# A third PSUM slot for the transposes of the attention probabilities

### What is the reference?

```python
xn = layernorm(x)                                  # (8, 2048, 1024)
q, k, v = split(einsum('bnd,ed->bne', xn, w_qkv))  # inner width 512, one head
sim = einsum('bid,bjd->bij', q, k) * 512 ** -0.5   # causal mask
attn = softmax(sim)
s = einsum('bnd,od->bno', attn @ v, w_out) + b_out
g = silu(ffn(xn))      # h = silu(xn @ wg.T) * (xn @ wu.T); h @ wd.T, hidden 3072
out = x + s * g        # wg, wu, wd are int32 values times 1/127
```

### What does the change do?

The groups of transposed probabilities rotate over three PSUM slots: the lower and the upper half of psC, and the upper half of psB. A group in the psB slot also waits for the last eviction of psB into stl. The last reader of the psB slot is carried along in psb5_free, also into and out of the oaf transposes, which used all three slots already.

```diff
--- before.py
+++ after.py
@@ -519,6 +519,7 @@
     pe_scores_l = [None] * NT
     ve_sevac_cnt = None
     last_psC_evac = {0: ("ve", k.cnt["ve"]), 1: ("ve", k.cnt["ve"])}
+    psb5_free = [None]
 
     def emit_scores(i):
         ncols = (i + 1) * 128
@@ -617,18 +618,23 @@
             emit_scores(nxt[i])
         k.wait("te", "se", se_exp[i])
         pT_ready = []
+        tr_slots = [psC.ap()[:, 0:512], psC.ap()[:, 512:1024], psB.ap()[:, 512:1024]]
+        tr_free = [last_psC_evac[0], last_psC_evac[1], psb5_free[0]]
         for g in range((i + 4) // 4):
-            half = g % 2
-            k.wait("te", last_psC_evac[half][0], last_psC_evac[half][1])
+            sl = g % 3
+            if tr_free[sl] is not None:
+                k.wait("te", tr_free[sl][0], tr_free[sl][1])
+            if sl == 2 and ve_sevac_cnt is not None:
+                k.wait("te", "ve", ve_sevac_cnt)
             jmax = min(4, i + 1 - g * 4)
             for j4 in range(jmax):
                 j = g * 4 + j4
-                k.op("te", lambda e, half=half, j4=j4, j=j: e.transpose(
-                    psC.ap()[:, half * 512 + j4 * 128: half * 512 + (j4 + 1) * 128],
+                k.op("te", lambda e, sl=sl, j4=j4, j=j: e.transpose(
+                    tr_slots[sl][:, j4 * 128:(j4 + 1) * 128],
                     pfull.ap()[:, j * 128:(j + 1) * 128], ident.ap()),
                     inc=("pe" if j4 == jmax - 1 else None))
             pe_tr = k.cnt["pe"]
-            src = psC.ap().rearrange("p (h c n) -> p h c n", h=2, c=4)[:, half, 0:jmax]
+            src = tr_slots[sl].rearrange("p (c n) -> p c n", c=4)[:, 0:jmax]
             g4 = g * 4
             k.wait("se", "pe", pe_tr)
             k.op("se", lambda e, g4=g4, jmax=jmax, src=src: e.activation(
@@ -642,11 +648,15 @@
                     pT[1].ap()[:, g4: g4 + jmax, :], src, SP,
                     pT[0].ap()[:, g4: g4 + jmax, :], ALU.mult, ALU.subtract))
                 k.drain_inc("ve", "ve")
-                last_psC_evac[half] = ("ve", k.cnt["ve"])
-                pT_ready.append(("ve", k.cnt["ve"]))
+                done = ("ve", k.cnt["ve"])
             else:
-                last_psC_evac[half] = ("se", se_c)
-                pT_ready.append(("se", se_c))
+                done = ("se", se_c)
+            tr_free[sl] = done
+            if sl < 2:
+                last_psC_evac[sl] = done
+            else:
+                psb5_free[0] = done
+            pT_ready.append(done)
         pe_ptr_done[i] = k.cnt["pe"]
         if ve_sevac_cnt is not None:
             k.wait("te", "ve", ve_sevac_cnt)
@@ -674,7 +684,7 @@
         se_oaf = k.cnt["se"]
         k.wait("te", "se", se_oaf)
         oat_slots = [psC.ap()[:, 0:512], psC.ap()[:, 512:1024], psB.ap()[:, 512:1024]]
-        slot_free = [last_psC_evac[0], last_psC_evac[1], None]
+        slot_free = [last_psC_evac[0], last_psC_evac[1], psb5_free[0]]
         slot_evac = [None] * 3
         oa_evac_m = [None] * KQ
         for m in range(KQ):
@@ -704,6 +714,8 @@
             oa_evac_m[m] = slot_evac[sl]
         last_psC_evac[0] = slot_evac[0]
         last_psC_evac[1] = slot_evac[1]
+        if slot_evac[2] is not None:
+            psb5_free[0] = slot_evac[2]
         if nxt.get(i) is not None:
             softprep_exp(nxt[i])
         if ve_sevac_cnt is None:
```

### What does the profiler show before the change?

How to read it: one execution, slowest core, us unless ns; L and a number is a source line. 1 busy time by engine, 2 the same in 40 slices (tenths; PEclk the granted TensorE clock), 3 DMA queues, 4 the chain that set the end, 5 groups by cost and what they waited for, 6 DMA issues and landing times.

```text
span 2009.8 us, 20477 instructions; the slowest of 8 cores (1994.0 to 2009.8 us)
## 1 busy us (share of the span) xinstructions
PE 1654.4 (82%) x7748; PEld 788.4 (39%) x7748; DVE 426.2 (21%) x724; ACT 258.8 (13%) x415; POOL 1.9 (0%) x7
## 2 busy tenths in 40 slices
PE   4555678886845388887999998999979999899995
PEld 3334443332412134443444443444434444344442
DVE  5222221112211122222222003221032210222201
ACT  2222220002211022221001010010010100101001
POOL 0000000000000000000000000000000000000000
PEclk9777788888966599998999999999989999899998
DMA  4110100001899600002334334334243342433323
GB/s 128 32 32 22 42 1 22 21 0 43 110 115 115 89 22 22 32 21 53 74 76 100 103 98 108 82 75 126 74 126 79 78 123 77 126 76 81 105 74 125
DMA packets 235969, 146.17 MB, mean 73 GB/s; under 512 B 202785, under 2 KB 211233, under 8 KB 235298
## 3 DMA queue, kind: packets, MB, share of 16 engines
q1 hardware_dynamic: 234674, 123.89, 23.4%
q0 software_dynamic: 624, 18.87, 8.5%
q10 hardware_dynamic: 576, 2.10, 0.3%
HBM read 146.94 MB, written 35.65 MB: 91 GB/s over the span
## 4 chain that ended last, share of the span: by engine, by line
PE 74%; DMA 8%; DVE 7%; ACT 4%; issue 3%; another core or an unknown queue 2%; DVEq 1%; ACTq 0%; SPq 0%
PE psA L247 49%; PE psA L913 8%; DMA sscr<-stl 5%; PE psB L665 4%; PE psB L913 4%; PE psC L913 4%; PE psB L729 4%; DMA xin<-x 2%; DVE xnT_lo L448 1%; DMA wub<-wub_scr 1%; ACT xnsc L425 1%; DVE otl L943 1%; DVE otl L946 1%; DMA wof_st<-woutT 1%
## 5 line engine op out<-in xcount | busy, mean ns | idle before, releaser
L247 PE MATMUL psA<-xnT_hi,wgb 128*128 128x512 f16 x768 | 296.4, 386 | 36.5 <-DMA wub<-wub_scr 34.5
L247 PE MATMUL psA<-xnT_lo,wgb 128*128 128x512 f16 x768 | 296.0, 385 | 0.0
L247 PE MATMUL psA<-xnT_hi,wub 128*128 128x512 f16 x768 | 291.1, 379 | 0.0
L247 PE MATMUL psA<-xnT_lo,wub 128*128 128x512 f16 x768 | 291.1, 379 | 0.0
L829 DVE SCALAR_TENSOR_TENSOR hfs<-psA,hsc 128x512 f32<-128x512 f32 x96 | 66.4, 692 | 476.8 <-PE psA L247 473.1
L247 PE MATMUL psA<-xnT_hi,wqh 128*128 128x512 f16 x256 | 106.5, 416 | 50.6 <-DVEq L979 50.6
L821 ACT ACTIVATE hsc<-psA,zeroc 128x512 f32<-128x512 f32 x96 | 66.2, 689 | 599.4 <-PE psA L247 560.8
L247 PE MATMUL psA<-wvh,xnT_hi 128*128 128x256 f16 x256 | 80.4, 314 | 70.6 <-DVEq L979 70.6
L247 PEld LDWEIGHTS psA<-xnT_hi,wgb 128*128 128x128 f16 x768 | 76.2, 99 | 133.1 <-issue 46.0
L913 PE MATMUL psA<-wdb,hT_hi 128*128 128x512 f16 x384 | 115.5, 383 | 11.0 <-DVEq L979 10.9
L913 PE MATMUL psA<-wdb,hT_lo 128*128 128x512 f16 x384 | 116.2, 385 | 0.0
(11 more groups left out here) (104 smaller groups left out, 1682.6 us busy)
## 6 DMA issues: line engine op xcount, KB each, us to landing
wgb<-wgb_scr SPq DMA_DIRECT2D x96, 256.0 KB, 3.4
wub<-wub_scr SPq DMA_DIRECT2D x96, 256.0 KB, 3.9
wdb<-wdb_scr SPq DMA_DIRECT2D x96, 256.0 KB, 2.6
xt<-x SPq DMA_DIRECT2D x16, 512.0 KB, 3.9
sscr<-stl SPq DMA_DIRECT2D x16, 512.0 KB, 2.6
sin<-sscr SPq DMA_DIRECT2D x16, 512.0 KB, 7.3
xin<-x SPq DMA_DIRECT2D x16, 512.0 KB, 8.3
out<-otl SPq DMA_DIRECT2D x16, 512.0 KB, 3.2
```

The source lines that it names most:

```text
L247: k.op("te", lambda e, lf=lf, rf=rf, j=j, n=n, pf=psum_ap_fn: e.matmul(pf(), lf(), rf(), start=(j == 0), stop=(j == n - 1)), inc=(inc if j ...
```

### How long did it take before?

| what | value |
|---|---|
| median of 3 runs | 2012.75 us (2008.95 to 2043.25) |
| the profiled execution | 2011.32 us, span of its slowest core 2009.8 us |
| TensorE matmul busy | 1654.4 us, 82% of the span |
| VectorE busy | 426.2 us, 21% |
| ScalarE busy | 258.8 us, 13% |
| transposes of pfull (L626) | 136, 21.5 us busy |
| idle of TensorE just before them, put down to VectorE | 71.8 us in 10 waits, the longest 36.5 us |
| attention on the time axis | about 480 to 930 us |

### What did the forecast say?

Each attention tile's work was taken to run in a row: transposes, their two reads, product with v, output product. Gains of 0.9 + 1.1 + 2.0 = 4.0 us gave 2008 us, 0.2% below the median before, range 2002 to 2016.

### Did it help?

The edit hardly moved the run time (-0.25%).

With the change the kernel takes 2008.72 us in the median of 41 runs, against 2010.87 us before in 41 runs; the medians take in disturbed runs, which the ratio leaves out. The ratio of the undisturbed runs is 0.9975, with a 95% interval of 0.9965 to 0.9985: 5.0 us less, between 3.0 and 7.0 us. The profiled execution took 2011.84 us, its slowest core spans 2010.3 us. On that core TensorE's sums hardly moved; ahead the page, with busy time, share of the span and instructions of each engine.

The account below looks back on a forecast made before the run.

Parts of the forecast that it names:

- The main cause: Attention: third group's transposes run inside the idle wait for VectorE's first read, which also releases the fourth group; 4.0 us.
- Tiles 8 to 11, the third group leaves the chain: Attention tiles with one to four blocks in the third group: about 0.4 to 0.6 us each, 2.0 us together.
- Tile 12, the fourth group released earlier: Fourth group released by the read of the first instead of the second: start moves from 736.33 to about 735.45, 0.9 us.
- Tile 13, both groups: Last two blocks: 1.54 us of transposes and wait shrink to about 0.4 us, 1.1 us gained.
- Tiles 15 and 14: Ahead of the long store waits: could give another 2 us, but an earlier arrival will mostly be waited away.
- The extra wait: Wait for psB's eviction adds nothing: it is fulfilled before VectorE can read this tile's groups at all.
- reading one half of psB while the product with v is written to the other: Named risk: reads of psB's upper half slow the product; at 5 to 10 us, about 2019 us. Over 2% slower: 0.03.

Follow-up runs that it names:

- the later comparison: The unedited change run again beside the kernel before, on another chip than four of the follow-up kernels; ratio 0.9994 (0.9966 to 1.0021).

### Why was the prediction right, and what was off in its sum?

The prediction said 2008 us, within 2% of before, and 4.0 us less by shorter chains in attention tiles 8 to 13. The time came out at 2008.72 us, with a ratio of 0.9975 (0.9965 to 0.9985) in the first comparison and 0.9994 (0.9966 to 1.0021) in a later one. That it lies within 1 us of the forecast is in part luck: the forecast started from a median of 2012.75 us in three runs, 41 runs gave 2010.87 us, and the shorter waits give about 2.5 us and not 4.0.

**The main cause** is the one that it named: in tiles 8 to 13 the transposes of the third group run inside TensorE's wait for VectorE's read of the first, and the fourth group is released by the first group's read. TensorE's clock falls to half speed now and then, and not equally often on all cores. With 0.43 us taken off for each us at half speed, the stretch from the eviction of tile 2 (VectorE's read of its result out of psB) to that of tile 8 shrinks from 236.3 us to 234.1 and 233.8 us in two profiled executions, 2.2 to 2.5 us. With the third slot but the old waits the stretch stayed at 236.5 us, so it is the waits and not the slot. With only the fourth group's wait put back it was 234.9 us: some 1.4 us belong to the third group and about 1 us to the fourth.

**The step that was off is the size of the terms.** The forecast sum was 4.0 us; by tile, the runs give about 2.7 us.

- Tiles 8 to 11, the third group leaves the chain: forecast 0.4 to 0.6 us each, 2.0 us together. Measured at full clock from eviction to eviction: tile 11 from 23.03 to 22.56 us, tile 10 from 22.98 to 22.63, tile 9 from 22.31 to 22.06; tile 8, at an equal 6.8 us of low clock, from 20.60 to 20.38. That is 0.47 + 0.35 + 0.25 + 0.22 = 1.3 us. The forecast took 0.41 us for two transposes, the length of a piece of the chain, which runs to the modelled end of the last one. With the change the first eight transposes of tile 12 start 0.87 us ahead of the next four, which is 0.11 us each, and two cost tile 9 0.25 us.
- Tile 12, the fourth group released earlier: forecast 0.9 us, measured from 23.92 to 23.04 us, 0.88 us.
- Tile 13, both groups: forecast 1.1 us. On the slowest cores the first matmul with v came 3.38 us behind the start of the eviction of the tile before, against 4.25 us, so 0.87 us earlier. But there TensorE was granted 0.50 in both kernels. Over the whole tile, at about 10.9 us of low clock, the kernel with the change took 24.40 us where a core with the old waits in this tile (the change on tiles 15 and 14 alone) took 24.88: 0.5 us. That the work moved forward then ran longer at half speed is my reading and was not tested.
- Tiles 15 and 14: forecast to be waited away at the stores, and they were. With the change on these two alone the ratio was 1.0003, and VectorE still stood 26 to 41 us for a store ahead of each of the next evictions.

**The extra wait costs nothing**, as forecast, and so does reading one half of psB while the product with v is written to the other: with the new slot and the old waits the stretch took 236.5 us at equal clock, where the kernel before took 236.3, and 236.6 with extra transposes, old slots and old waits. The Trainium skill, in PSUM — Partial Sum Buffer, section "Summary: rules for kernel authors", advises to read PSUM during matmuls from a different bank than they write; the two halves used here are 512 float32 columns each, which by that page is one bank each. These 236.5 us agree with it as far as they go: no run here reads the bank that is being written.

**What the prediction left out is the granted clock.** The first comparison's gain, 3.0 to 7.0 us, lies above the 2.5 us of the waits. In its profiled executions the stretch held 12.1 us less low-clock time (clock not granted, counted as time at 1.2 GHz), which by the 0.43 us above makes up 5.2 of its 7.4 us. Of these 12.1 us, 11.2 lie in tiles 13, 3, 12 and 4, and 0.9 in the seven tiles from 11 to 8. How much is caused by the change stays open. For it: in tile 8, every core of four kernels with the old waits there (32 of 32) spent 6.8 us at the low clock, and 7 of 16 cores with the change spent none and needed 17.0 in place of 20.4 us; and eight extra transposes in the idle time, all waits kept, brought six of eight cores there too. Against it: tile 10 fell to the low clock for 3.4 us on 9 of 16 cores with the change and on 3 of those 32; the four kernels with the old waits had 22.9 to 32.7 us of low-clock time in the stretch, the change 20.6 and 22.3; and in the later comparison the clock over all undisturbed runs was 0.9175 with and without the change, where the cores' mean fell by 1.9 us (standard error 1.1), about what the waits alone give. So with the change the falls of the clock sit in other tiles; that it makes them fewer in sum isn't shown. That the rest of the first comparison's 5.0 us is clock was not shown.

### What carries over to other kernels?

A further buffer takes a wait off the path only if what follows doesn't need the same event: here the first matmul with v waited for the same VectorE read, so the wait moved from one line to the next (7.6 us there, 7.8 to 12.0 us here) and only the work now done inside it was gained. Size such work by the spacing of the instructions, not by the length of a piece of the chain, which holds the pipeline's tail as well. For gains of a tenth of a per cent, compare tile by tile at equal granted clock over all cores, behind tiles that also ran at equal clock; total times say too little.

### What did the runs show that I had not expected?

- The low clock costs 0.50 us of each us that it lasts where TensorE sets the pace: with the change tile 8 took 17.01 us on core 3 with none of it and 20.38 us on others with 6.8 us. A part can come back in the next tile: with the change tile 4 took 1.69 us longer with 3.4 us at the low clock (22.97 against 21.28), and tile 11 behind it 0.54 us less (22.01 against 22.55), because TensorE, being late, found ScalarE's exponentials ready. The windows row of core 3 in tile 8 (us, busy us of TensorE and the others, granted clock, DMA share, GB/s):

```profile
897.01:914.02 17.01, 13.24 (x64) 6.17 (x63) 4.44 (x10) 3.90 (x8) 0.00 (x0) 1.00 0.08 31
```

- Cores with the same program and the same waits differ by up to 24 us of low-clock time in a stretch of 250 us (13.4 to 37.8 us with the new slot and the old waits), that is by 10 us of time (242.3 to 252.6), and the slowest core decides. The Trainium skill, in TensorE: Matmul & The Clock Gate, section "A second HAM failure mode: psum-queue depth-cycling", says that short idle pieces between groups of matmuls can make the clock swing between its two levels; the trace of tile 8 agrees: granted 0.83 on average with its idle pieces, and 1.00 on six of eight cores once eight transposes filled one of them.
- More work can be faster: with eight extra transposes in one of its idle pieces tile 8 took 17.23 us in place of 20.60.
- Besides full and half speed the records show a granted clock of 0.81. It came on pairs of neighbouring cores, for 1 to 25 us of the stretch in five of the eight profiled executions (before, too) and for 116 and 123 us on two cores of the kernel with eight extra transposes, which spanned 2014.8 and 2025.4 us where the other six spanned 1982.6 to 1995.4. What brings it is not known from these runs.
